# Later waits for the layer-0 q/k stores, half of the first loads behind them, and layer-1 values copied by VectorE

## The chip, the cores and the metric

The kernel runs on one core of a Trainium2 chip. The metric is the device time of one execution in microseconds (us). Before the change three runs gave 873.12, 875.32 and 875.49 us, a median of 875.32. The core has five engines that run their own instruction streams and meet only at semaphores: TensorE (PE in the profile, its weight loads PEld), VectorE (DVE), ScalarE (ACT), GpSimd (POOL) and SyncE (SP), which here only issues DMAs.

## The reference, cut to what matters

Two transformer layers over x of shape 8 images x 512 tokens x 128 channels, 16 heads of 8 channels each, all float32:

```
xn = layernorm(x)
x  = x + attn0(xn) + ffn0(xn)      # causal softmax attention with a gate per head; ffn0: token shift, sigmoid(r) * (relu(k)^2 W_v)
xn = layernorm(x)
x  = x + attn1(xn) + ffn1(xn)      # attn1: q, k with rotary and GELU, v = gelu(xn wkv + bkv) wv + bv
                                   # ffn1: (silu(gate) * up) down, each operand rounded to FP4 in blocks of 16
```

q and k enter the score matmuls as three bf16 parts (rounded, rest, rest of the rest), so that the products keep float32 accuracy.

## The kernel before

The program is a row of blocks. In each block every engine runs its own stream; at the end of a block all engines meet, and none begins the next one before all have come. The blocks are `layer0_front`, `attention` for layer 0, `layer_norm_stats` (short), `layer1_front` and `attention` for layer 1.

**layer0_front** loads x and the weights, makes the layer norm, q, k, v, the first FFN and sums over later tokens, one image (512 tokens) per pass, software-pipelined over NB + 2 = 10 passes. ScalarE, VectorE and GpSimd split q and k into the three bf16 parts in the tiles `qp` and `kp` (two buffers each, by image parity); GpSimd makes the last part of q (line 746) and so signals `q_split`, VectorE the last part of k (line 589). SyncE writes the parts to DRAM, to `q_img` and `k_img`, with three DMAs per image and side (`store_q`, line 156, and `store_k`, line 163), because the attention wants another layout: partitions hold 48 rows of a head. SyncE's order is: `store_k(n)`, then `store_q(n - 2)`. In pass n = 8, before `store_q(6)`, it issues the first loads of the attention: `load_quad` (line 171) for quads 0 to 3. A quad is four heads of an image, so there are 32 quads; each load is four DMAs of 96 KB into one of six buffers of `kh` and `qm`, and counts up the semaphore `qk_in` of that buffer. Behind the last `store_q(7)` SyncE waits for the late weights and then, in lines 269 to 271, for the landing of the stores of the last two images. Stores of image m are counted in one of three semaphores: image 0 has its own, and odd and even images the other two. Before a buffer of `qp` or `kp` is written again, ScalarE waits for the landing of the store of two images earlier (`round_k`, `round_q`), so only the stores of images 6 and 7 are still open at the end.

**attention** works on units, five per quad, in a ring of three PSUM slots. Matmuls of kind a (lines 849 and 861, the second adds the mask) make scores with queries on the partitions, VectorE reduces them to row maxima (line 978); GpSimd splits the maxima, TensorE turns them and ScalarE writes them as `nrows`; SyncE places them into `qm` (`place_max`, line 1198). Matmuls of kind b (line 878) make the scores again, transposed and less the maxima; ScalarE takes the exponential (line 1064), GpSimd masks, TensorE multiplies by the values (line 894). Kind a runs A_LEAD = 12 units ahead of kind b: at the start TensorE makes 12 units of kind a, which need quads 0, 1 and, from the eleventh unit on, quad 2; kind b begins when the first maxima have landed. SyncE's stream is: `place_max(0)`; then for each q `place_max(q + 1)` and `load_quad(q + 4)`.

**layer1_front** makes the second layer's q, k, v and the FP4 FFN, one image per pass (n from -1 to 8; image n + 1 is "ahead", n "here", n - 1 "behind"). Of the order of VectorE this matters: in a pass it quantizes x of image n + 1 (lines 1220 to 1228, and 1524, 1526), subtracts for the rest of k (line 1556), makes two rotated parts, scales h of image n, then `gated(n + 1, 0)` (line 1552: silu(gate) from SBUF times up from PSUM), rounding steps, `gated(.., 1)`, two rotated parts (line 1533), `add_h` (line 1544), `gated(.., 2)`, `subtract_h` (line 1548), `gated(.., 3)`, `add_down` (line 1565). TensorE may make the next gate/up product (`gate_up`, lines 1337 and 1338) only when the last `gated` has read PSUM (`h_tile`), and ScalarE makes `silu` (line 1458) out of it. ScalarE's order around the values is:

```
silu(n + 1, 2)
copy_values(n + 1)
if n + 2 < NB:
    copy_xt(n + 2)
silu(n + 1, 3)
```

`copy_values` (line 1462) moves the values of an image, 128 x 512 float32, from PSUM (`ps_lv`) into `v_all`. The latent matmul of the next image writes `ps_lv` and waits for it. GpSimd adds the rotated parts (`qc` line 1610, `kc` line 1616) and multiplies x and h by their block scales (line 1242; the one for h waits for `subtract_h`, signal `h_rounded`).

Of the kernel before, what the change touches and what calls it, by code (L numbers as in the profile page):

```python
# [14 lines left out]
P = 128  # L15
NB = 8
T = 512
# [51 lines left out]
def build(nc, a, out):  # L69
# [8 lines left out]
    with ctx:  # L78
# [22 lines left out]
        half = sb("half", [P, NB * TT, 6])  # L101
        qk_in = [sem(f"qk_in{i}") for i in range(IMAGES)]
# [6 lines left out]
        stats = sem("e_stats")  # L109
        layer0_front(nc, sem, a, x, ones, ident, tri, identb, amask, kh, rowb, colb, w0, w1, nlater, gpos, wy, wsc,  # L110
                     v_all, later, q_img, k_img, qm, qk_in, half, rot, wkv, bkv, wv)
        attention(nc, sem, 0, x, qm, kh, ident, identb, amask, w0[:, 3, :], gpos, nlater, v_all, later,
                  q_img, k_img, ones, qk_in, rowb, signals, half, stats, out)
# [3 lines left out]
                  q_img, k_img, ones, qk_in, rowb, signals, half, stats, out)  # L117
# [57 lines left out]
STORED = 16 * 3  # L175
PRELOADED = 4
# [16 lines left out]
def layer0_front(nc, sem, a, x, ones, ident, tri, identb, amask, kh, rowb, colb, w0, w1, nlater, gpos, wy, wsc,  # L193
                 v_all, later, q_img, k_img, qm, qk_in, half, rot, wkv, bkv, wv):
# [4 lines left out]
    with ExitStack() as c:  # L199
# [23 lines left out]
        qp, kp = sb("qp", [P, 2, 3, T], BF16), sb("kp", [P, 2, 3, T], BF16)  # L223
# [12 lines left out]
        q_stored, k_stored = [[sem(f"c_{k}_stored{e}") for e in range(3)] for k in "qk"]  # L236
        x_in = [sem(f"c_x_in{b}") for b in range(NB)]
        with nc.Block() as blk:  # L238
            @blk.sync
            def _(sp):  # L240
# [14 lines left out]
                for n in range(NB + 2):  # L255
                    if n < NB:
                        sp.wait_ge(s["k_split"], n + 1)
                        store_k(sp, k_img, n, kp[:, n % 2, :, :], k_stored[stored_by(n)])
                    if n == NB:
                        sp.wait_ge(s["consts"], 1)  # L260
                        sp.wait_ge(k_stored[2], STORED)
                        sp.wait_ge(q_stored[2], STORED)
                        for m in range(PRELOADED):
                            load_quad(sp, m, q_img, k_img, qm, kh, qk_in)
                    if n >= 2:
                        sp.wait_ge(s["q_split"], n - 1)
                        store_q(sp, q_img, n - 2, qp[:, n % 2, :, :], q_stored[stored_by(n - 2)])
                sp.wait_ge(s["late_in"], 96)
                for e in range(2):
                    sp.wait_ge(q_stored[e], stored_count(NB - 2 + e) + STORED)  # L270
                    sp.wait_ge(k_stored[e], stored_count(NB - 2 + e) + STORED)

# [518 lines left out]
def attention(nc, sem, layer, x, qm, kh, ident, identb, amask, wo, gpos, nlater, v_all, later, q_img, k_img, ones, qk_in, rowb, s,  # L791
              half, stats, out):

    L = f"a{layer}_"
    with ExitStack() as c:
# [22 lines left out]
        with nc.Block() as blk:  # L818
# [369 lines left out]
            def _(sp):  # L1188
# [11 lines left out]

                place_max(0)
                for q in range(QUADS):
                    if q + 1 < QUADS:
                        place_max(q + 1)
                    if q + PRELOADED < QUADS:
                        if q >= 2:
                            sp.wait_ge(s["b_filled"], base["b_filled"] + 5 * (q - 1))
                        load_quad(sp, q + PRELOADED, q_img, k_img, qm, kh, qk_in)
                    if layer == 1 and q % 4 == 0 and q >= 8:
                        store_out(q // 4 - 2)  # L1210
# [37 lines left out]
def layer1_front(nc, sem, a, x, rstd, shift, ident, rowb, colb, w1, wy, v_all, q_img, k_img, qm, kh, qk_in,  # L1248
                 rot, wkv, bkv, wv):

    with ExitStack() as c:
# [26 lines left out]
        with nc.Block() as blk:  # L1278
# [114 lines left out]
            def _(act):  # L1393
# [66 lines left out]
                def copy_values(m):  # L1460
                    act.wait_ge(s["v_mm"], m + 1)
                    nc.scalar.activation(v_all[:, m, :], ps_lv[:, :], ACT.Identity).then_inc(s["v_ready"], 1)

# [16 lines left out]
                for n in range(-1, NB + 1):  # L1480
# [21 lines left out]
                    if ahead:  # L1502
# [4 lines left out]
                        copy_values(n + 1)  # L1507
# [5 lines left out]
            def _(dve):  # L1513
# [53 lines left out]
                for n in range(-1, NB + 1):  # L1567
# [22 lines left out]
                    if ahead:  # L1590
                        gated(n + 1, 2)
# [90 lines left out]
```

## Time and profile before

| what | value |
|---|---|
| runs before, us | 873.12, 875.32, 875.49 (median 875.32) |
| the profiled execution, us | 875.39, its span from first to last instruction 873.7 |
| busy, us (share) | PE 713.4 (82%), DVE 691.1 (79%), ACT 538.6 (62%), POOL 432.1 (49%) |
| mean granted TensorE clock | 0.910 of full speed |
| layer0_front | 0 to 125.5 us |
| attention of layer 0 | 125.5 to 384.8 us |
| layer_norm_stats | 385.1 to 387.2 us |
| layer1_front | 387.5 to 610.2 us |
| attention of layer 1 | 610.5 us to the end |

A share of busy time is a mean over stages with different limits; the stage borders above are the first instructions after the engines met. "SPq" marks DMA issues in SyncE's queue: the time shown is that of issuing, and a DMA lands later. "[1.84 <-PE x]" at the end of a row of the timeline says how long the engine had been idle and what released it.

### The profile page before, as it was taken

Reading aid. Unit: us, or ns where it says so; the run is one execution under the profiler, and the core shown is the slowest. Engines: PE = TensorE matmul, PEld = TensorE weight load, DVE = VectorE, ACT = ScalarE, POOL = GpSimd, SP = SyncE. Lnnn points to the kernel's source line nnn. Section 1 sums busy time; section 2 is a strip of 40 time slices with the busy share of each in tenths; the row PEclk is TensorE's granted clock in tenths of the full one; section 3 lists DMA queues with packets and bytes.
Section 4 is the critical chain, followed back from the end, with each engine's and each line's share of the span. In section 5 each row is a group of like instructions: output and inputs, shape, how many; then the busy total and the mean of one; then the engine's idle time right before and its main releaser. Section 6 shows DMA issues by size and latency. Waiting matters only on the chain. (4 is left out here: it accounts for less than half of the span.)

```text
span 873.7 us, 23179 instructions
## 1 busy us (share of the span) xinstructions
PE 713.4 (82%) x9365; PEld 371.7 (43%) x9365; DVE 691.1 (79%) x1006; ACT 538.6 (62%) x822; POOL 432.1 (49%) x947
## 2 busy tenths in 40 slices
PE   3798617999999999967877777775699999999997
PEld 2565402444444444433344444444244444444443
DVE  5579728989888998755898888965888888888881
ACT  2677404777777777855564545541377777777775
POOL 2146534667666756622443444432256555655662
PEclk9999955999999999978798989877589999999998
DMA  7034460122222222000221201241022212222210
GB/s 218 37 109 145 169 193 24 55 58 59 58 58 58 58 59 57 4 1 1 72 73 72 73 13 61 73 145 72 21 58 59 70 44 66 70 70 58 70 34 26
DMA packets 62650, 59.48 MB, mean 68 GB/s; under 512 B 10160, under 2 KB 57808, under 8 KB 62544
## 3 DMA queue, kind: packets, MB, share of 16 engines
q1 hardware_dynamic: 61680, 56.95, 20.8%
q8 instruction: 75, 1.23, 0.6%
q10 hardware_dynamic: 864, 1.05, 0.4%
q14 instruction: 31, 0.25, 0.1%
HBM read 29.92 MB, written 27.26 MB: 65 GB/s over the span
## 5 line engine op out<-in xcount | busy, mean ns | idle before, releaser
L978 DVE TENSOR_REDUCE a_nmax<-a_ring 128x2 f32<-128x1024 f32 (+3 forms) x448 | 393.9, 913 | 44.7 <-PE a_ring L861 37.8
L1064 ACT ACTIVATE a_probs<-a_ring 128x1024 f32<-128x1024 f32 x320 | 325.6, 1021 | 104.2 <-PE a_ring L878 101.7
L1154 POOL TENSOR_SCALAR_AFFINE_SELECT a_probs<-a_probs 128x256 f32<-128x256 f32 (+1 forms) x448 | 190.4, 439 | 152.7 <-ACT a_probs L1064 152.0
L894 PE MATMUL a_ps_o<-a_probs,a_vh 128*25 128x256 f32 (+2 forms) x2560 | 189.7, 389 | 0.0
L849 PE MATMUL a_ring<-kh,qm 48*64 48x512 bf16 (+3 forms) x2048 | 135.1, 319 | 40.1 <-PEq L238 16.7
L878 PE MATMUL a_ring<-qm,kh 51*64 51x512 bf16 (+3 forms) x2048 | 135.0, 319 | 7.9 <-DMA qm<-a_nrows 6.3
L878 PEld LDWEIGHTS a_ring<-qm,kh 51*64 51x64 bf16 x2048 | 42.8, 105 | 110.3 <-issue 63.1
L849 PEld LDWEIGHTS a_ring<-kh,qm 48*64 48x64 bf16 x2048 | 53.1, 109 | 79.2 <-ACT a_probs L1064 30.6
L861 PE MATMUL a_ring<-amask,identb 64*64 64x128 bf16 (+2 forms) x1280 | 86.2, 239 | 0.0
L894 PEld LDWEIGHTS a_ps_o<-a_probs,a_vh 128*25 128x25 f32 x2560 | 53.9, 103 | 59.1 <-POOL a_probs L1154 17.1
L1458 ACT ACTIVATE f_act_g<-f_ps_g 128x352 f32<-128x352 f32 x32 | 14.8, 463 | 61.3 <-PE f_ps_u L1338 61.3
L861 PEld LDWEIGHTS a_ring<-amask,identb 64*64 64x64 bf16 x1280 | 39.9, 113 | 10.8 <-issue 0.5
L1346 PE MATMUL f_ps_h<-ident,f_hy 128*128 128x128 f32 (+1 forms) x96 | 19.2, 315 | 28.0 <-ACT f_ht L1470 14.6
L1322 PE MATMUL f_ps_r<-f_xt,w 128*128 128x512 f32 x64 | 41.7, 786 | 0.0
L1337 PE MATMUL f_ps_g<-f_wg,f_xqt 128*128 128x352 f32 x64 | 29.5, 547 | 13.8 <-DVE f_h L1552 13.7
L1072 ACT ACTIVATE a_nrows<-a_ps_w 48x128 bf16<-48x128 bf16 x64 | 16.7, 261 | 38.6 <-PE a_ps_w L906 36.9
L1552 DVE TENSOR_TENSOR f_h<-f_act_g,f_ps_u 128x352 f32<-128x352 f32 x32 | 16.5, 517 | 28.0 <-ACT f_act_g L1458 27.9
L1616 POOL TENSOR_TENSOR f_kc<-f_kc,f_ks 128x512 f32<-128x512 f32 x8 | 19.3, 2414 | 39.0 <-DVE f_ks L1533 39.0
L1242 POOL TENSOR_TENSOR f_xy<-f_xy,f_xsc 128x512 f32<-128x512 f32 x8 | 11.1, 1391 | 46.8 <-DVE f_xy L1526 46.8
L731 POOL TENSOR_TENSOR c_vsum<-v_all 128x128 f32<-128x128 f32 x8 | 3.7, 459 | 61.6 <-ACT v_all L433 61.6
L1028 DVE TENSOR_TENSOR x<-x,a_ring 128x512 f32<-128x512 f32 x16 | 11.0, 688 | 26.9 <-PE a_ring L930 26.9
L1127 POOL TENSOR_TENSOR a_nparts<-a_nmax,ones 128x16 bf16<-128x16 f32 x64 | 14.2, 221 | 36.5 <-DVE a_nmax L993 21.9
(233 smaller groups left out, 1163.8 us busy)
## 6 DMA issues: line engine op xcount, KB each, us to landing
kh<-k_img SPq DMA_DIRECT2D x128, 96.0 KB, 2.2
qm<-q_img SPq DMA_DIRECT2D x128, 96.0 KB, 2.2
k_img<-c_kp SPq DMA_DIRECT2D x8, 384.0 KB, 2.4
q_img<-c_qp SPq DMA_DIRECT2D x8, 384.0 KB, 3.3
q_img<-f_qp SPq DMA_DIRECT2D x8, 384.0 KB, 2.6
k_img<-f_kp SPq DMA_DIRECT2D x8, 384.0 KB, 3.1
x<-in_x SPq DMA_DIRECT2D x8, 256.0 KB, 7.4
k_img<-c_kp SPq DMA_DIRECT2D x8, 256.0 KB, 2.7
```

The source lines that it names most:

```text
L849: nc.tensor.matmul(ps[64 * half:64 * half + 64, r, at:at + (i + 1) * P], qm[rows, im, ab, i * P + 64 * half:i * P + 64 * half + 64], kh[ro ...
L861: last = nc.tensor.matmul(out, identb[rows, rows], mask, start=False, stop=True, skip_group_check=True)
L878: last = nc.tensor.matmul(ps[64 * half:64 * half + 64, r, at:at + T - j * P], kh[rows, im, ab, j * P + 64 * half:j * P + 64 * half + 64], ...
L894: last = nc.tensor.matmul(ps_o[32 * k:32 * k + OW + VW, c0:c1], vh[:, j, 8 * (m // 2 % 2) + 2 * k + m % 2, :], probs[:, m % 2, v, r, c0 + ...
L978: nc.vector.tensor_reduce(out, ins, AX.X, ALU.max, negate=True).then_inc(s["a_reduced"], 1)
L1064: nc.scalar.activation(probs[:, m % 2, v, :, :].rearrange("p r t -> p (r t)"), ring[:, SLOT["b", g], :, :].rearrange("p r t -> p (r t)"), ...
L1072: nc.scalar.activation(nrows[:, :], ps_w[0:48, 0:64].bitcast(BF16), ACT.Identity).then_inc(s["nrows_ready"], 1)
L1154: nc.gpsimd.affine_select(diagonal, diagonal, [[0, diagonal.shape[1]], [1, P]], ALU.is_ge, 0.0, base=0, channel_multiplier=-1).then_inc(s[ ...
L1322: nc.tensor.matmul(ps_r[k % 2][:, :], w1[:, k, :], xt[:, :], start=True, stop=True).then_inc(s["r_mm"], 1)
L1337: nc.tensor.matmul(ps_g[:, 0:INNER], xqt[:, t * P:t * P + P], wg[:, 0:INNER], start=True, stop=True)
L1346: done = nc.tensor.transpose(ps_h[0:w, k * P:k * P + P], hy[:, m % 2, t * INNER + at:t * INNER + at + w], ident[:, :])
L1616: nc.gpsimd.tensor_tensor(kc[:, :], kc[:, :], ks[:, :], ALU.add).then_inc(s["k_sum"], 1)
```

## The change

There are three edits. The waits for the stores of images 6 and 7 leave the end of `layer0_front`; SyncE has them in the attention of layer 0, ahead of the loads of the first quad of image 6 (q = 20) and of image 7 (q = 24). The tiles `qp` and `kp` and the store semaphores are for that made outside the block. Of the first four quads, two are loaded where four were, and quads 2 and 3 in the attention of layer 0, ahead of `place_max(0)`. And `copy_values` of `layer1_front` becomes a `tensor_copy` of VectorE, between `add_h` and `gated(.., 2)`.

```diff
@@ layer0_front, SyncE @@
                         sp.wait_ge(s["consts"], 1)
                         sp.wait_ge(k_stored[2], STORED)
                         sp.wait_ge(q_stored[2], STORED)
-                        for m in range(PRELOADED):
+                        for m in range(FIRST):            # FIRST = 2, PRELOADED = 4
                             load_quad(sp, m, q_img, k_img, qm, kh, qk_in)
                     if n >= 2:
                         sp.wait_ge(s["q_split"], n - 1)
                         store_q(sp, q_img, n - 2, qp[:, n % 2, :, :], q_stored[stored_by(n - 2)])
                 sp.wait_ge(s["late_in"], 96)
-                for e in range(2):
-                    sp.wait_ge(q_stored[e], stored_count(NB - 2 + e) + STORED)
-                    sp.wait_ge(k_stored[e], stored_count(NB - 2 + e) + STORED)
@@ attention, SyncE @@
+                if layer == 0:
+                    for m in range(FIRST, PRELOADED):
+                        load_quad(sp, m, q_img, k_img, qm, kh, qk_in)
                 place_max(0)
                 for q in range(QUADS):
...
                         if q >= 2:
                             sp.wait_ge(s["b_filled"], base["b_filled"] + 5 * (q - 1))
+                        n = q // 4 + 1
+                        if q % 4 == 0 and n >= NB - 2:
+                            for stored_to in late_stores:
+                                sp.wait_ge(stored_to[stored_by(n)], stored_count(n) + STORED)
                         load_quad(sp, q + PRELOADED, q_img, k_img, qm, kh, qk_in)
@@ layer1_front, ScalarE @@
                         silu(n + 1, 2)
-                        copy_values(n + 1)
                         if n + 2 < NB:
                             copy_xt(n + 2)
@@ layer1_front, VectorE @@
+                def copy_values(m):
+                    dve.wait_ge(s["v_mm"], m + 1)
+                    nc.vector.tensor_copy(v_all[:, m, :], ps_lv[:, :]).then_inc(s["v_ready"], 1)
...
                     if ahead:
+                        copy_values(n + 1)
                         gated(n + 1, 2)
                     if here:
                         subtract_h(n)
```

In layer 1 the attention is called with no late stores, and `layer1_front` still waits for its own stores at its end.

## Rows read from the trace of the kernel before

**Rows 1.** SyncE's DMA issues at the end of layer0_front, timeline (start, us, engine, line, what, count)
```profile
110.68 1.06 SPq L171 DMA_DIRECT2D kh<-k_img  x2
...
117.51 1.18 SPq L171 DMA_DIRECT2D qm<-q_img  x2
118.74 4.08 SPq L156 DMA_DIRECT2D q_img<-c_qp  x6
```

**Rows 2.** SyncE's waits from 100 to 126 us (us in total, times, longest)
```profile
SPq L270 <- DMA q_img<-c_qp: 2.1, 1, 2.1
```

**Rows 3.** Timeline: GpSimd's last work of the block, its first of the next
```profile
115.65 1.15 POOL L746 TENSOR_TENSOR c_qp<-c_qrest,c_qp 128x512 bf16<-128x512 f32 x1 [0.74 <-ACT c_qp L453]
...
125.53 1.43 POOL L1109 MEMSET a_vh<- 128x1600 f32 x1 [8.73 <-POOLq L238]
```

**Rows 4.** Timeline: the same border between layer1_front and its attention
```profile
609.49 0.69 DVE L1565 TENSOR_TENSOR x<-x,f_ps_d 128x512 f32<-128x512 f32 x1 [9.76 <-PE f_ps_d L1354]
610.46 1.43 POOL L1109 MEMSET a_vh<- 128x1600 f32 x1 [8.67 <-POOLq L1278]
```

**Rows 5.** Timeline, start of attention 0: eleventh unit, first maxima placed
```profile
136.04 0.64 PE L849 MATMUL a_ring<-kh,qm 48*64 48x512 bf16 x4 [0.38 <-DVE a_nmax L978]
...
138.56 6.21 SPq L1198 DMA_DIRECT2D qm<-a_nrows  x4
```

**Rows 6.** The loads of line 171, 100 to 150 us
```profile
DMA to landing us min/median/max: 2.1/2.3/3.4
```

**Rows 7.** Two passes of layer1_front by windows (us, busy by engine, clock, DMA)
```profile
494.40:520.50 26.10, 19.67 (x78) 11.62 (x78) 22.18 (x30) 13.25 (x29) 10.79 (x6) 0.87 0.17 61
520.50:545.50 25.00, 18.57 (x78) 11.12 (x78) 22.19 (x30) 13.25 (x29) 10.80 (x6) 0.93 0.18 64
```

**Rows 8.** Timeline of layer1_front where image 4's values are copied, four engines
```profile
500.98 1.62 DVE L1544 TENSOR_TENSOR f_hy<-f_hy,f_hp 128x1408 f32<-128x1408 f32 x1
501.14 2.58 POOL L1616 TENSOR_TENSOR f_kc<-f_kc,f_ks 128x512 f32<-128x512 f32 x1 [4.84 <-DVE f_ks L1533]
...
502.51 0.52 DVE L1552 TENSOR_TENSOR f_h<-f_act_g,f_ps_u 128x352 f32<-128x352 f32 x1
502.94 2.26 DVE L1548 TENSOR_TENSOR f_hy<-f_hy,f_hp 128x1408 f32<-128x1408 f32 x1
503.08 0.86 PE L1337 MATMUL f_ps_g<-f_wg,f_xqt 128*128 128x352 f32 x2 [1.40 <-DVE f_h L1552]
...
504.57 0.46 ACT L1458 ACTIVATE f_act_g<-f_ps_g 128x352 f32<-128x352 f32 x1 [1.84 <-PE f_ps_u L1338]
505.12 0.51 DVE L1552 TENSOR_TENSOR f_h<-f_act_g,f_ps_u 128x352 f32<-128x352 f32 x1
505.28 2.59 POOL L1242 TENSOR_TENSOR f_hy<-f_hy,f_hsc 128x1408 f32<-128x1408 f32 x1 [1.56 <-DVE f_hy L1548]
505.56 0.68 DVE L1565 TENSOR_TENSOR x<-x,f_ps_d 128x512 f32<-128x512 f32 x1
...
506.86 1.04 DVE L1222 TENSOR_SCALAR f_xsc<-f_xam 128x32 f32<-128x32 f32 x1
```

**Rows 9.** Line 1222 for x in layer1_front: duration min/median/max in ns
```profile
L1222 DVE TENSOR_SCALAR f_xsc<-f_xam x8: 182/1046/1050, 389.9 to 558.0; 128x32 f32<-128x32 f32 x8
```

**Rows 10.** Timeline, layer0_front: a one-input VectorE operation that reads PSUM
```profile
112.02 0.81 DVE L595 TENSOR_SCALAR c_qf<-c_ps_q,c_qscale,c_qbias 128x512 f32<-128x512 f32 x1 [3.73 <-POOL c_qp L746]
```

**Rows 11.** Timeline of layer1_front: the passes of image 0, 1 and 7
```profile
405.51 0.52 DVE L1552 TENSOR_TENSOR f_h<-f_act_g,f_ps_u 128x352 f32<-128x352 f32 x1 [0.72 <-ACT f_act_g L1458]
...
432.04 0.52 DVE L1552 TENSOR_TENSOR f_h<-f_act_g,f_ps_u 128x352 f32<-128x352 f32 x1 [1.12 <-ACT f_act_g L1458]
...
433.19 0.43 DVE L1222 TENSOR_SCALAR f_xsc<-f_xam 128x32 f32<-128x32 f32 x1
...
583.60 0.52 DVE L1552 TENSOR_TENSOR f_h<-f_act_g,f_ps_u 128x352 f32<-128x352 f32 x1 [1.13 <-ACT f_act_g L1458]
...
587.10 1.23 DVE L1556 TENSOR_TENSOR f_krest<-f_kf,f_kp 128x512 f32<-128x512 f32 x1 [2.38 <-ACT f_kp L1447]
```

More of the change, by code:

```diff
@@ L101, in build @@
         half = sb("half", [P, NB * TT, 6])
+        qp, kp = sb("qp", [P, 2, 3, T], BF16), sb("kp", [P, 2, 3, T], BF16)
         qk_in = [sem(f"qk_in{i}") for i in range(IMAGES)]
@@ L109, in build @@
         stats = sem("e_stats")
+        q_stored, k_stored = [[sem(f"c_{k}_stored{e}") for e in range(3)] for k in "qk"]
         layer0_front(nc, sem, a, x, ones, ident, tri, identb, amask, kh, rowb, colb, w0, w1, nlater, gpos, wy, wsc,
-                     v_all, later, q_img, k_img, qm, qk_in, half, rot, wkv, bkv, wv)
+                     v_all, later, q_img, k_img, qm, qk_in, half, rot, wkv, bkv, wv, qp, kp, q_stored, k_stored)
         attention(nc, sem, 0, x, qm, kh, ident, identb, amask, w0[:, 3, :], gpos, nlater, v_all, later,
-                  q_img, k_img, ones, qk_in, rowb, signals, half, stats, out)
+                  q_img, k_img, ones, qk_in, rowb, signals, half, stats, out, (q_stored, k_stored))
         layer_norm_stats(nc, sem, half, stats, rstd, shift)
@@ L116, in build @@
         attention(nc, sem, 1, x, qm, kh, ident, identb, amask, w1[:, 4, :], gpos, nlater, v_all, later,
-                  q_img, k_img, ones, qk_in, rowb, signals, half, stats, out)
+                  q_img, k_img, ones, qk_in, rowb, signals, half, stats, out, ())
 def layer_norm_stats(nc, sem, half, stats, rstd, shift):
@@ L175 @@
 STORED = 16 * 3
+FIRST = 2
 PRELOADED = 4
@@ L193, in layer0_front @@
 def layer0_front(nc, sem, a, x, ones, ident, tri, identb, amask, kh, rowb, colb, w0, w1, nlater, gpos, wy, wsc,
-                 v_all, later, q_img, k_img, qm, qk_in, half, rot, wkv, bkv, wv):
+                 v_all, later, q_img, k_img, qm, qk_in, half, rot, wkv, bkv, wv, qp, kp, q_stored, k_stored):
     DH = D // 2
@@ L222, in layer0_front @@
         qrest, krest = sb("qrest", [P, T]), sb("krest", [P, T])
-        qp, kp = sb("qp", [P, 2, 3, T], BF16), sb("kp", [P, 2, 3, T], BF16)
         r, kr, ka = sb("r", [P, T]), sb("kr", [P, T]), sb("ka", [P, T])
@@ L235, in layer0_front @@
         s = {k: sem("c_" + k) for k in names}
-        q_stored, k_stored = [[sem(f"c_{k}_stored{e}") for e in range(3)] for k in "qk"]
         x_in = [sem(f"c_x_in{b}") for b in range(NB)]
@@ L791, in attention @@
 def attention(nc, sem, layer, x, qm, kh, ident, identb, amask, wo, gpos, nlater, v_all, later, q_img, k_img, ones, qk_in, rowb, s,
-              half, stats, out):
+              half, stats, out, late_stores):
     L = f"a{layer}_"
@@ L1458, in silu @@
                     nc.scalar.activation(act_g[:, t % 2, :], ps_g[:, 0:INNER], ACT.Silu).then_inc(s["silu_ready"], 1)
-                def copy_values(m):
-                    act.wait_ge(s["v_mm"], m + 1)
-                    nc.scalar.activation(v_all[:, m, :], ps_lv[:, :], ACT.Identity).then_inc(s["v_ready"], 1)
                 def copy_h(m, t):
```

## The prediction

> **What bounds the kernel now.** The change touches two places, so I read those two and not the whole. First the page's busy shares: no engine is busy throughout, so each stage has its own limit. Then the timeline around the end of the first block, all engines. There the limit is SyncE's queue. GpSimd's last instruction, the third part of q for image 7, ends at 115.65 + 1.15 = 116.80, and its next comes at 125.53 [rows 3]; the other engines have stopped before that. SyncE is issuing meanwhile: eight pairs of loads from 110.68 to 118.69, then the six DMAs of the last two q stores from 118.74 to 122.82 [rows 1]. By the waits of its queue it then stands 2.1 us for the landing of the last q store [rows 2], and 0.6 us later (125.53 less 124.92) the attention begins. So from 116.80 on nobody computes, and the 8.7 us are: 1.9 us of loads still being issued, 4.1 us of stores, 2.1 us of landing, 0.6 us of meeting.
>
> Second, the passes of the second layer's front, by windows. A pass takes 25.0 or 26.1 us with VectorE busy for 22.2 of them, the fuller engine by far (TensorE 18.6 to 19.7, ScalarE 13.25); the longer pass is the one with the lower granted clock, 0.87 against 0.93 [rows 7]. This speaks against the third edit, which gives VectorE an instruction more and takes one from an engine that has time. But busy time in a row counts instructions that stand. The timeline of one pass [rows 8] shows two that do. `subtract_h` (line 1548) takes 2.26 us where `add_h` of the same shape and inputs takes 1.62. GpSimd's add of line 1616 starts at 501.14 beside `add_h` and ends at 503.72; 2.26 less 1.62 puts the true start of `subtract_h` at about 503.6, when that add ends. And line 1222, on 32 columns, takes 1.04 us where it can take 0.18 [rows 9]: it ends at 507.90, when GpSimd's scaling of h (505.28 + 2.59 = 507.87) has ended. So two VectorE instructions per pass wait for GpSimd inside their own duration, 0.64 and 0.86 us long. Whether added VectorE work costs anything depends on whether it falls ahead of these.
>
> **Edit 1 and 2: the end of the first block.** Removed: four waits at the end (the landing, 2.1 us) and four of the eight pairs of loads ahead of the stores. Eight pairs took 8.0 us [rows 1], so four take 4.0 and SyncE is free for `store_q(6)` at 110.68 + 4.0 = 114.7. Three issues of a q store are half of 4.08, 2.04 us: free at 116.7. `store_q(7)` needs GpSimd's part, which comes at 116.80 [rows 3]; so now GpSimd is what is late, by 0.1, and the issues end at 116.85 + 2.04 = 118.9. The wait for the late weights is long met. Then the engines meet: 0.28 us at the other border (609.49 + 0.69 = 610.18 to 610.46 [rows 4]) and 0.61 at this one [rows 1 to 3], which came behind four more waits. Between these bounds I take the middle, 0.45, as the border is the same and the waits are fewer: the attention begins at 119.35 instead of 125.53. Rounded, 6.1 us are gained (5.9 to 6.3 by the two bounds).
>
> What this moves: eight more DMAs at the head of SyncE's stream in the attention. They take 4.0 us, 119.4 to 123.4, ahead of `place_max(0)`. That was issued 13.0 us after the block began (138.56 less 125.53 [rows 5, 3]), so now at 132.4: 9 us of room. Quad 2 is first needed by the eleventh unit, 10.5 us after the beginning (136.04 [rows 5]), so at 129.9. Its four issues end at 121.4; the slowest landing of this line was 3.4 us [rows 6]; with the data of the last store ahead of it (2.1 us of landing left [rows 2]) it is there by 127. Quad 3 comes 2 us later and is needed five units later. Cost nothing; without that cover each us of lateness would be one of the time. The new waits at q = 20 and 24 stand ahead of two loads and the `place_max` behind them, but the stores that they ask for were issued some 150 us earlier: nothing.
>
> **Edit 3: the values on VectorE.** Eight copies of 128 x 512 from PSUM leave ScalarE. That gains nothing: the `silu` behind it had been idle 1.84 us for TensorE [rows 8], and this is in turn waiting for `gated(.., 2)` (1.40 us). The copy's price on VectorE is not in the trace. From below, 0.43 us, the step from 502.51 to 502.94 of an operation on 352 columns that reads PSUM [rows 8]; from above, 0.81 us, a scaling of 512 columns out of PSUM with two pointer operands [rows 10]. Nearest is line 1565, 512 columns with one input from PSUM: 0.68 recorded, less 0.08 of overlap with the next (as between 502.94 + 2.26 and 505.12): 0.60. I take 0.60.
>
> The Trainium skill (VectorE: DVE Perf Modes, The TRN2 errata) gives a PSUM to SBUF copy as 120 + 512 cycles at 0.96 GHz, by which an estimate is 0.66 us; the forecast would be higher by about 0.1 us.
>
> Now put it into rows 8. The copy runs at 502.51 (its matmuls are done), `gated(.., 2)` at 503.11 to 503.54, `subtract_h` asks at 503.54 and still waits to 503.6: it ends at 505.2 as before. GpSimd's scaling of h starts at 505.28 as before and ends at 507.87. The other branch is later: TensorE's gate/up, `silu` and `gated(.., 3)` hang on `gated(.., 2)` by 505.12 - 502.51 = 2.61 us, so `gated(.., 3)` comes at 505.72, 0.60 late, then `add_down` and the reduction, and line 1222 is reached at 507.46 instead of 506.86. It had to wait to 507.9 anyway. It now stands 0.26 us instead of 0.86, and ends when it did. So in such a pass the copy costs 0. Five of eight passes are such: 1046 ns is the median of line 1222's eight durations [rows 9].
>
> The other three: image 0 has the idle time itself (0.72 us ahead of `gated(0, 2)` [rows 11]): 0. Image 1: there `gated(.., 3)` waits 1.12 us for `silu` and line 1222 takes only 0.43, so 0.25 of standing absorbs 0.25 of 0.60: +0.35. Image 7: the chain goes `gated(7, 3)` at 583.60, where VectorE waits on `silu`, and then by ScalarE to line 1556 at 587.10, which waited 2.38 us for ScalarE [rows 11]; nothing of GpSimd's lies between: +0.6. Together +0.95 us.
>
> Why the copy itself does not stand: the `gated` at 502.51 reads PSUM and one tile in SBUF and takes its usual 0.52 us in the middle of GpSimd's add, while `subtract_h`, with both inputs in SBUF, waits [rows 8]. The Trainium skill has this as a rule (SBUF — State Buffer, Who interferes with whom): VectorE and GpSimd share a port pair as an exclusive lock, and a VectorE instruction with at most one SBUF input outside the 2-port modes does not contend. This trace agrees, with 2.26 against 1.62 us; if the copy were to lock too, the sum would be that of the third rival.
>
> **The sum.** It is made against the profiled execution, 875.39 us (span 873.7, 1.7 around it), which is 0.07 above the median of 875.32. 875.39 - 6.1 + 0.95 = 870.2 us.
>
> **The rivals.** (a) The copy at its full price. If line 1222 or `subtract_h` does not absorb what I say, seven passes pay 0.60: 875.39 - 6.1 + 4.2 = 873.5. For it: VectorE is the fullest engine of the passes [rows 7]. Against: both waits end with a GpSimd instruction to 0.1 us [rows 8].
>
> (b) The meeting of the engines still lasts until the last store has landed. Then 2.1 us and the longer 0.61 come back: 872.5. For it: no border in this trace has been passed with an open store. Against: the wait is recorded at line 270, which goes [rows 2].
>
> (c) Slower: the copy takes what `subtract_h` takes and so stands behind GpSimd's add. Its place is 502.51 to 503.6, so it ends at 504.2. `gated(.., 2)` then is 1.7 us late, `subtract_h` 1.05, GpSimd's scaling of h 1.05, and line 1222 ends 1.05 late in five passes: 5.3; image 1 pays 1.4, image 7 1.7. 875.39 - 6.1 + 8.4 = 877.7, and with a copy of 0.8 instead of 0.6 us, 879.1. It decides from a recorded copy of some 1.7 us. For it: this is how a small one-input instruction behaves at line 1222. Against: that one reads SBUF, the copy PSUM.
>
> (d) The clock. TensorE waits 1.40 us ahead of line 1337 now [rows 8], and 2.0 with the copy; where the granted clock falls there, `gated(.., 3)` waits 1.1 us for `silu`, as in images 1 and 7 [rows 11]. If that happened in all five quiet passes each would lose 1.2 + 0.6 - 0.86, about 0.9: 875.39 - 6.1 + 0.95 + 4.6 = 874.8. The other way, everything behind the first block comes 6 us earlier, and one or two passes may change from 26.1 to 25.0 [rows 7] or back.
>
> **How the numbers follow.** The forecast 0.70 (868.0 to 872.0 with its own bounds: 0.2 on the meeting, 0.3 on the copy in two passes, two passes of clock to either side), (a) 0.11, (b) 0.06, (c) 0.05, (d) 0.08. The time is that of the likeliest, 870.2. The range is 868.0 to 873.5, which takes in (a) and (b). A measurement of this kernel tells 0.3% from no change, 2.6 us: faster means under 872.7. That is the forecast, (b) in half its cases, and part of (a) with a cheaper copy or a kinder clock: 0.78. Same 0.17: the rest of (a) and (b), (d), and half of (c). Slower 0.05: the rest of (c) and a little of (d).
>
> **What would show it.** In the timeline after: two pairs of issues per quad, so four pairs of line 171 from 110.7, line 156 for image 7 from 116.9, and GpSimd's memset of the attention at 119.2 to 119.6 (near 122 would be (b)). The eleventh unit still 10.5 us after the start and `place_max(0)` 13.0. In a quiet pass a copy of about 0.7 us recorded, `subtract_h` down from 2.26 to about 1.65, line 1222 from 1.04 to about 0.45, and the pass still 25.0 or 26.1; the distance of the block's first to last instruction 222.7 + 0.95. A copy of 1.7 us would be (c), an idle time at `gated(.., 3)` of 1.7 us in every pass (d), a `subtract_h` that ends 0.6 later (a). What would make it wrong most simply is a change of granted clock in either attention, which no row here bounds.

## The result, and the profile after

The changed kernel takes 866.47 us in the median of 13 runs (860.42 to 869.37), the kernel before 874.78 in 13 runs beside it (871.73 to 875.49). The ratio is 0.9896, with a 95% interval of 0.9875 to 0.9918: faster by 8.3 us between the medians (9.1 by the ratio), where 5.1 were forecast. The forecast's range began at 868.0. The 13 times of the changed kernel fall into two groups, five from 860.4 to 862.7 and eight from 866.4 to 869.4; the profiled execution, 860.42 us with a span of 858.7, is of the lower one.

Set stage against stage, the two profiled executions differ by 15.0 us (875.39 less 860.42), and this is where:

| stretch | before | after | difference |
|---|---|---|---|
| start to GpSimd's last instruction of the first block | 116.80 | 115.78 | -1.0 |
| from there to the first instruction of attention 0 | 8.73 | 2.89 | -5.8 |
| attention 0, to the first instruction of the layer norm statistics | 259.61 | 259.57 | 0.0 |
| statistics and front of layer 1, to attention 1 | 225.32 | 217.21 | -8.1 |
| attention 1, to the end of the span | 263.24 | 263.25 | 0.0 |

The first row is scatter: over all fourteen profiles of this document that stretch takes 115.4 to 116.8 us, and with the first block unchanged it took 115.36 too. The two attentions are the same, which rules out the change of clock there that the forecast had named as its simplest way to be wrong. The second row is the border. Its lines in the timeline of the changed kernel answer to [rows 1, 3]:

```profile
113.71 4.13 SPq L158 DMA_DIRECT2D q_img<-qp  x6
...
114.63 1.15 POOL L744 TENSOR_TENSOR qp<-c_qrest,qp 128x512 bf16<-128x512 f32 x1 [0.74 <-ACT qp L451]
...
118.67 1.43 POOL L1107 MEMSET a_vh<- 128x1600 f32 x1 [2.89 <-POOLq L239]
...
131.70 1.65 SPq L1196 DMA_DIRECT2D qm<-a_nrows  x2
```

GpSimd stands 2.89 us where it stood 8.73. SyncE's last three issues begin at 115.81 and end at 117.85, and 0.82 us later the attention begins. The waits of SyncE's queue in the changed kernel show what is late now, and the landing (line 270 in [rows 2]) has gone:

```profile
SPq L158 <- POOL qp L744: 0.4, 1, 0.4
```

The first maxima are placed at 131.70, 13.0 us after the attention began, and the eleventh unit starts at 129.19, 10.5 us after it, both just as before [rows 5]: the eight loads ahead of them cost nothing.

The large difference is in the front of layer 1, where the forecast had +0.95. Here are lines of one pass of the changed kernel, 23.60 us long, from its timeline; they answer to [rows 8]:

```profile
467.43 0.69 DVE L1552 COPY v_all<-f_ps_lv 128x512 f32<-128x512 f32 x1
468.03 0.52 DVE L1556 TENSOR_TENSOR f_h<-f_act_g,f_ps_u 128x352 f32<-128x352 f32 x1
468.46 1.67 DVE L1548 TENSOR_TENSOR f_hy<-f_hy,f_hp 128x1408 f32<-128x1408 f32 x1
468.60 0.86 PE L1342 MATMUL f_ps_g<-f_wg,f_xqt 128*128 128x352 f32 x2 [1.99 <-DVE f_h L1556]
469.30 1.29 PE L1343 MATMUL f_ps_u<-f_wu,f_xqt 128*128 128x352 f32 x2
470.51 1.92 PE L1321 MATMUL f_ps_lv<-f_xt,wkv 128*32 128x512 f32 x2
471.12 0.52 DVE L1556 TENSOR_TENSOR f_h<-f_act_g,f_ps_u 128x352 f32<-128x352 f32 x1 [0.99 <-ACT f_act_g L1463]
472.87 0.18 DVE L1227 TENSOR_SCALAR f_xsc<-f_xam 128x32 f32<-128x32 f32 x1
478.33 0.66 PE L1314 MATMUL f_ps_t<-ident,f_xy 128*128 128x128 f32 x4 [1.48 <-POOL f_xy L1247]
478.82 1.88 PE L1327 MATMUL f_ps_r<-f_xt,w 128*128 128x512 f32 x4
480.54 0.76 PE L1342 MATMUL f_ps_g<-f_wg,f_xqt 128*128 128x352 f32 x2
```

VectorE does nearly what was forecast: a copy of 0.69 us, `subtract_h` 1.67 instead of 2.26, line 1222 (now 1227) down to 0.18 instead of 1.04. About 0.45 was forecast there; it is 0.18 because `gated(.., 3)` comes 3.09 us behind `gated(.., 2)` and not 2.61. What was not forecast is TensorE. The transposes of quantized x take 0.66 us, the four matmuls behind them 1.88, and gate/up 0 begins 2.21 us after the first transpose. The same three lines of the kernel before, in the pass ahead of that of [rows 8]:

```profile
488.25 1.12 PE L1309 MATMUL f_ps_t<-ident,f_xy 128*128 128x128 f32 x4 [2.39 <-POOL f_xy L1242]
489.15 3.03 PE L1322 MATMUL f_ps_r<-f_xt,w 128*128 128x512 f32 x4
492.02 0.76 PE L1337 MATMUL f_ps_g<-f_wg,f_xqt 128*128 128x352 f32 x2
```

The same work on the same shapes took 3.77 us from first transpose to gate/up 0. That is the granted clock, for most of it at its lower level, 1.2 GHz, against 2.4 in the changed kernel. In the passes of 26.1 us, with a mean clock of 0.87, the lower level lasts longer, and the same stretch takes 4.33 us (513.18 to 517.51). In the changed kernel the lower level is there too, but earlier: in the second half of gate/up 3, the product that `gated(.., 3)` reads (1.29 us against 0.76), and in the latent matmul behind it (1.92 against about 1.04). By windows, one line per pass from one `gated(.., 2)` to the next (us, length, busy by engine, granted clock, DMA), two passes of the kernel before and then two of the changed one:

```profile
477.60:502.50 24.90, 18.50 (x78) 11.12 (x78) 22.16 (x30) 13.22 (x29) 10.76 (x7) 0.93 0.18 64
502.50:528.60 26.10, 19.67 (x78) 11.62 (x78) 22.18 (x30) 13.25 (x29) 10.78 (x7) 0.87 0.17 61
```

```profile
444.30:468.00 23.70, 18.32 (x78) 10.60 (x78) 20.96 (x31) 12.86 (x27) 10.27 (x7) 0.93 0.18 66
491.60:515.00 23.40, 18.32 (x78) 10.61 (x78) 21.08 (x31) 12.98 (x27) 10.32 (x7) 0.93 0.19 68
```

Note that the mean clock of a window is 0.93 in a pass of 24.9 us and in one of 23.4. What counts is not how much of a pass runs at the lower level, but which instructions. Busy time of VectorE fell by 1.1 to 1.2 us per pass though it has an instruction more: its two stands inside instructions are gone (0.59 and 0.86 us), less the 0.69 of the copy; the rest, 0.44 us, is in the two rounding steps of h beside GpSimd's `qp`, 0.89 and 1.73 us before and 1.29 and 0.89 now.

By the starts of `gated(.., 2)` the front's difference lies here (us; the front is from its first instruction to the memset of attention 1; the last two columns are two more profiles of the changed kernel, which come up below):

| part of the front | before | after | again | third |
|---|---|---|---|---|
| first instruction to `gated(1, 2)` | 40.69 | 39.93 | 40.08 | 41.87 |
| pass of image 1 | 23.37 | 23.72 | 23.73 | 23.37 |
| passes of images 2 to 6 | 128.18 | 121.96 | 121.59 | 126.06 |
| `gated(7, 2)` to the end | 30.68 | 29.20 | 29.44 | 29.20 |
| the front | 222.92 | 214.81 | 214.84 | 220.50 |

The first row says little: it lies between 38.7 and 42.1 us over the fourteen profiles, whichever engine copies.

### The profile page after: what moved, and what is told of

Read it like the earlier page. It is cut to its first block and busy times, and to the rows that moved or that the text cites. A ratio compares the mean times of both kernels' runs of the same rounds, so it can differ in the third digit from the quotient of the medians.

```text
span 858.7 us, 23179 instructions
## 1 busy us (share of the span) xinstructions
PE 706.9 (82%) x9365; PEld 369.2 (43%) x9365; DVE 686.7 (80%) x1014; ACT 535.1 (62%) x814; POOL 430.5 (50%) x947
## 5 line engine op out<-in xcount | busy, mean ns | idle before, releaser
L1342 PE MATMUL f_ps_g<-f_wg,f_xqt 128*128 128x352 f32 x64 | 27.7, 515 | 17.9 <-DVE f_h L1556 17.7
L1351 PE MATMUL f_ps_h<-ident,f_hy 128*128 128x128 f32 (+1 forms) x96 | 19.2, 315 | 24.9 <-ACT f_ht L1471 14.5
L1327 PE MATMUL f_ps_r<-f_xt,w 128*128 128x512 f32 x64 | 36.4, 697 | 0.0
```

Source lines behind the costliest of these rows:

```text
L1327: nc.tensor.matmul(ps_r[k % 2][:, :], w1[:, k, :], xt[:, :], start=True, stop=True).then_inc(s["r_mm"], 1)
L1342: nc.tensor.matmul(ps_g[:, 0:INNER], xqt[:, t * P:t * P + P], wg[:, 0:INNER], start=True, stop=True)
L1351: done = nc.tensor.transpose(ps_h[0:w, k * P:k * P + P], hy[:, m % 2, t * INNER + at:t * INNER + at + w], ident[:, :])
```

## The experiments

Two questions were open. Why is the front of layer 1 faster? Theory C: the copy delays `gated(.., 2)`, TensorE idles 2.0 us instead of 1.4 ahead of gate/up 3, the clock falls there, and is up again when the critical transposes come. Rival S: everything behind the border lies 6 us earlier, and so the clock's stretches fall elsewhere. Rival R: ScalarE's relief or the order of VectorE helps. And how do the two edits at the border share their gain?

Passes below are distances between starts of `gated(.., 2)` of images 1 to 7 (six distances); the pass of image 1 begins with `gated(1, 2)`. The front is 222.9 us before.

**The border alone.** ScalarE copies the values again.

```diff
-                        copy_values(n + 1)          # VectorE, ahead of gated(n + 1, 2)
+                        copy_values(n + 1)          # ScalarE, behind silu(n + 1, 2), as before
```

> The two edits at the end of the first block alone; the values are copied by ScalarE again, as before. Theory C (clock): the changed kernel's second-layer front is 8 us shorter because the copy on VectorE delays gated(.., 2), TensorE then idles 2.0 instead of 1.4 us, its granted clock falls there and no longer in the matmuls between the transposes of x and gate/up. By it this kernel keeps passes of 24.9 to 26.1 us and a second-layer front of about 222.9 us, and gains only the 6 us of the border: about 868.8. Rival S (shift): the clock's stretches lie elsewhere because everything behind the border comes 6 us earlier, whoever copies; then the front of layer 1 is about 215 us here too, and the time near that of the changed kernel, 861 to 867.

Measured: 870.19 us (868.5 to 871.81, 5 runs), ratio 0.9936 with 0.9914 to 0.9957. Passes 23.37, 26.00, 24.95, 26.13, 25.02, 26.15; before they were 23.37, 25.97, 24.94, 26.12, 25.01, 26.14. The front is 223.2 us. Two passes by windows:

```profile
447.80:473.80 26.00, 19.56 (x78) 11.57 (x78) 22.20 (x30) 13.26 (x29) 10.80 (x7) 0.87 0.17 61
473.80:498.80 25.00, 18.51 (x78) 11.11 (x78) 22.24 (x31) 13.31 (x29) 10.84 (x7) 0.93 0.18 64
```

The passes are those of the kernel before to 0.03 us, with the front beginning 4.0 us earlier (its attention 0 took 2.0 us more in this profile). That is less than the 6.9 us of the changed kernel; the copy one place later, below, closes this gap.

**The copy alone,** on the kernel before.

> The kernel before with the third edit alone: VectorE copies the values of layer 1. Theory C: passes of 23.4 to 23.7 us, transposes of x 0.66 us and the rotated parts behind them 1.88 us (1.12 and 3.0 to 3.6 before), a second-layer front of about 215 to 217 us, and a time of 866 to 869. Rival S: front 223 to 224 us, time 875 to 876.

Measured: 867.82 us (866.99 to 872.9, 7 runs), ratio 0.9943 with 0.9918 to 0.9967. Passes 23.72, 23.74, 23.58, 23.38, 26.20, 25.06, front 215.7 us: those of the changed kernel (23.72, 23.74, 23.60, 23.38, 26.19, 25.05). The third edit makes the front short, without the border. Its times fall into two groups as well, five from 867.0 to 868.9 and two at 872.6 and 872.9.

**The copy one place later.** It is still VectorE's, but no longer delays `gated(.., 2)`.

```diff
-                        copy_values(n + 1)
                         gated(n + 1, 2)
+                        copy_values(n + 1)
```

> The changed kernel with VectorE's copy of the values one place later, behind gated(.., 2) and ahead of subtract_h, so that gated(.., 2) and the gate/up matmul behind it are not delayed, while ScalarE is relieved just the same. Theory C: TensorE idles 1.4 us ahead of the fourth gate/up, the clock falls later, in the rotated parts ahead of gate/up 0, and passes are 24.9 to 26.1 us again: front about 222.5 us, time about 868.5. Rival R (relief): what helps is that ScalarE's or VectorE's order is better with the copy gone from ScalarE; then passes are 23.4 us or shorter, time 861 to 867.

Measured: 868.77 us (867.15 to 872.73, 10 runs), ratio 0.9940 with 0.9925 to 0.9956. Passes 23.37, 25.85, 24.88, 26.09, 25.00, 26.14, front 221.3. From its timeline:

```profile
469.88 0.68 DVE L1552 COPY v_all<-f_ps_lv 128x512 f32<-128x512 f32 x1
...
470.01 0.86 PE L1342 MATMUL f_ps_g<-f_wg,f_xqt 128*128 128x352 f32 x2 [1.40 <-DVE f_h L1556]
470.48 1.66 DVE L1548 TENSOR_TENSOR f_hy<-f_hy,f_hp 128x1408 f32<-128x1408 f32 x1
...
473.79 1.04 DVE L1227 TENSOR_SCALAR f_xsc<-f_xam 128x32 f32<-128x32 f32 x1
...
480.12 1.12 PE L1314 MATMUL f_ps_t<-ident,f_xy 128*128 128x128 f32 x4 [2.39 <-POOL f_xy L1247]
...
481.02 2.97 PE L1327 MATMUL f_ps_r<-f_xt,w 128*128 128x512 f32 x4
```

ScalarE is relieved just the same, and the long passes are back: TensorE idles 1.40 us at gate/up 3 and 2.39 ahead of the transposes, which run at the lower level. Rival R falls, and the ratio is that of the border alone (0.9936). Rival S falls too: this front begins 6.6 us earlier than before, 0.3 us from where the changed kernel's does, and has the long passes, while the copy alone has the short ones with its front only 1.5 us earlier. The front is 1.9 us shorter than in the border's profile, but 1.6 of that lies ahead of `gated(1, 2)`. The copy here fills the 0.6 us in which `subtract_h` would stand (1.66 against 2.26), so it is free, and it brings nothing.

**Extra work only.** The kernel before, where VectorE is given a memset that nobody needs.

```diff
+                        nc.vector.memset(dump[:, :], 0.0)
                         gated(n + 1, 2)
```

> The kernel before with nothing taken away and one VectorE instruction added: a memset of 128 x 512 float32 into an unused tile, ahead of gated(.., 2) in each pass of the second layer's front. ScalarE still copies the values. If the delay of gated(.., 2) is what makes the changed kernel's passes short (theory C), this pure extra work makes the kernel faster: passes of 23.4 to 23.8 us where they were 24.9 to 26.1, at least in images 2 to 5, front 214 to 217 us, time 866 to 869. Rival: the copy itself or its place matters, and an added instruction costs 0 to 0.55 us in seven passes: time 874.7 to 878.5.

Measured: 871.54 us (869.74 to 873.14, 10 runs), ratio 0.9972 with 0.9955 to 0.9988. Passes 23.61, 23.38, 23.37, 26.33, 25.06, 26.24, front 219.5. An instruction was added, none removed, and the kernel is 0.28% faster. Its timeline shows the pattern of the changed kernel:

```profile
451.03 0.48 DVE L1592 MEMSET f_dump<- 128x512 f32 x1
451.43 0.46 DVE L1553 TENSOR_TENSOR f_h<-f_act_g,f_ps_u 128x352 f32<-128x352 f32 x1
451.94 0.86 PE L1338 MATMUL f_ps_g<-f_wg,f_xqt 128*128 128x352 f32 x2 [1.88 <-DVE f_h L1553]
453.70 1.92 PE L1317 MATMUL f_ps_lv<-f_xt,wkv 128*32 128x512 f32 x2
...
461.56 0.66 PE L1310 MATMUL f_ps_t<-ident,f_xy 128*128 128x128 f32 x4 [1.50 <-POOL f_xy L1242]
462.05 1.88 PE L1323 MATMUL f_ps_r<-f_xt,w 128*128 128x512 f32 x4
```

The gain is less than expected (866 to 869), because three of six passes fall back to 25 to 26 us, against two with the copy.

Taken together: in the five profiles in which nothing is put ahead of `gated(.., 2)` (before, the border alone, the copy one place later, and the waits alone and the loads alone below) all 25 passes of images 2 to 6 take 24.85 to 26.15 us. In the five in which it is delayed and no matmuls are added (the changed kernel three times, the copy alone, the memset) 12 of 25 take 23.4 to 23.7. That the delay makes the short passes is shown; how many of them keep the pattern varies, and with it the size. Not shown is the last link, that it is TensorE's longer idle time at gate/up 3 that brings the clock down there: no run changed that idle time alone.

**The clock held by other means.** The kernel before, with eight matmuls whose results nobody uses in the idle time ahead of the transposes. They write the PSUM bank that the transposes overwrite.

```diff
+                        if behind:
+                            for _ in range(8):
+                                nc.tensor.matmul(ps_t[:, 0:P], ident[:, :], ident[:, :], start=True, stop=True)
                         transpose_xq(n + 1)
```

> The kernel before with eight extra matmuls of 128 columns on the identity, results unused, ahead of the transposes of quantized x in each pass from image 2 on, in the 2.4 us in which TensorE is idle there. They change no other engine's work. Theory C: the clock doesn't fall there, transposes 0.6 us and rotated parts 1.9 us, passes 23.4 to 23.7 us for the six passes with the filler, front 214 to 216, time 866 to 869. Rivals S and R: passes stay at 24.9 to 26.1 us and the time at 874 to 876, or longer by what the extra matmuls delay.

Measured: 861.8 us (859.84 to 862.61, 4 runs), ratio 0.9848 with 0.9825 to 0.9871. Passes 23.81, then five of 23.38; front 209.9.

```profile
484.77 1.95 PE L1376 MATMUL f_ps_t<-ident 128*128 128x128 f32 x16
487.32 0.66 PE L1309 MATMUL f_ps_t<-ident,f_xy 128*128 128x128 f32 x4 [0.60 <-POOL f_xy L1242]
487.82 1.88 PE L1322 MATMUL f_ps_r<-f_xt,w 128*128 128x512 f32 x4
489.54 0.76 PE L1337 MATMUL f_ps_g<-f_wg,f_xqt 128*128 128x352 f32 x2
```

TensorE does 1.95 us more per pass, its idle time ahead of the transposes falls from 2.39 to 0.60, and 2.22 us lie between the first transpose and gate/up 0, as in the changed kernel. This one edit is worth more than the whole change, about 13 us. It was expected at 866 to 869, with a front 7 to 9 us shorter. The passes came as expected, 10.8 us shorter together, which is already more than that front allowed; another 2.3 us lie behind `gated(7, 2)`, where gate/up 3 of image 7 is now at the upper level too.

**The waits alone** at the border, and **the loads alone.** In the first, `FIRST` is 4 and no load is in the attention; in the second the four waits stay at the end of the block. Both copy on ScalarE.

> Only the waits at the end of the first block are moved; all four quads are still loaded ahead of the stores and ScalarE copies the values. SyncE ends its issues as before, 6.0 us behind GpSimd's last instruction, and the meeting takes 0.8 us as in the changed kernel: GpSimd idles 6.8 us there instead of 8.7, a gain of 1.9. If the meeting lasted until the stores have landed, it would idle 8.7 as before.

> Only the second half of the first loads is moved behind the stores; SyncE still waits for the landing of the last stores at the end of the first block, and ScalarE copies the values. SyncE's issues end 2.1 us behind GpSimd's last instruction, the landing takes 2.1 and the meeting 0.6 to 0.8: GpSimd idles 4.8 to 5.0 us at the border (8.7 before, 2.9 in the changed kernel). So of the 5.8 us of the two edits the loads bring some 3.8 and the waits the rest.

One execution each; the reading rests on the border in the timeline. First the waits alone, then the loads alone:

```profile
118.47 4.11 SPq L158 DMA_DIRECT2D q_img<-qp  x6
123.03 1.43 POOL L1107 MEMSET a_vh<- 128x1600 f32 x1 [6.50 <-POOLq L239]
```

```profile
113.89 4.25 SPq L158 DMA_DIRECT2D q_img<-qp  x6
...
121.28 1.43 POOL L1110 MEMSET a_vh<- 128x1600 f32 x1 [5.25 <-POOLq L239]
```

GpSimd's idle time at the border is 8.73 us before, 6.50 with the waits moved, 5.25 with the loads moved, 2.89 with both. So the waits are worth 2.2 to 2.4 us (1.9 expected) and the loads 3.5 to 3.6 (3.8 expected), and they add. In the first the meeting took 0.45 us (122.58 to 123.03), in the changed kernel 0.82; why they differ is open. Their whole times, 874.92 and 868.74 us, are single executions and say less; the first shows why. Its attention 0 took 261.5 us instead of 259.6, and that of the border alone 261.6: the clock came up later at its start. Windows of 6 us, beginning 22 and 28 us into attention 0, of the border alone and then of the changed kernel:

```profile
141.61:147.61 6.00, 5.92 (x77) 2.21 (x69) 4.76 (x7) 4.24 (x6) 4.53 (x12) 0.50 0.17 47
147.61:153.61 6.00, 5.65 (x98) 2.35 (x93) 4.62 (x6) 3.55 (x5) 3.40 (x11) 0.81 0.13 39
```

```profile
140.67:146.67 6.00, 5.92 (x89) 2.30 (x85) 5.17 (x7) 4.26 (x7) 4.64 (x12) 0.63 0.16 45
146.67:152.67 6.00, 5.65 (x117) 2.58 (x116) 5.50 (x9) 4.57 (x6) 4.00 (x13) 1.00 0.13 38
```

**The two groups of times.** The changed kernel, unchanged, twice more.

> The changed kernel once more, unchanged, because its 13 times fall into two groups, 860.4 to 862.7 and 866.4 to 869.4 us. If the profiled execution falls into the upper group, theory C expects that its second-layer front has more passes of 25 to 26 us than the two of the first profile (four or more), with the border and the attentions as before. Rival: the passes are the same and the attentions or the first block are longer.

> The changed kernel a third time, to catch an execution of the upper group (866.4 to 869.4). If it falls there, theory C expects more passes of 25 to 26 us in the second layer's front; the rival expects longer attentions or a longer first block. If it falls into the lower group again, the cause stays open.

The first came at 861.15 us, in the lower group, with two passes over 25 us and a front of 214.8, as in the first profile. The second came at 866.47, in the upper group: passes 23.37, 23.37, 26.32, 25.06, 26.23, 25.08, four over 25 us, front 220.5. The border (2.73 us) and the attentions were as in the others. From its timeline, the pass in which it changes:

```profile
470.22 0.86 PE L1342 MATMUL f_ps_g<-f_wg,f_xqt 128*128 128x352 f32 x2 [1.99 <-DVE f_h L1556]
471.60 1.04 PE L1321 MATMUL f_ps_lv<-f_xt,wkv 128*32 128x512 f32 x2
...
479.72 1.12 PE L1314 MATMUL f_ps_t<-ident,f_xy 128*128 128x128 f32 x4 [1.79 <-POOL f_xy L1247]
480.63 3.62 PE L1327 MATMUL f_ps_r<-f_xt,w 128*128 128x512 f32 x4
```

TensorE idled 1.99 us at gate/up 3 as in the pass shown above, but the clock stayed up there, and fell 9.5 us later on the critical transposes. So of the 5.7 us of front between this profile and the first, the two long passes more make 3.7 (4.1 in images 2 to 6, less 0.35 in image 1), and the stretch ahead of `gated(1, 2)`, 41.87 against 39.93 us, makes 1.9. Before it happens, each short pass has a little less of the lower level at gate/up 3: in the first profile `gated(.., 3)` follows `gated(.., 2)` by 3.81, 3.23, 3.09, 2.79 and then 2.55 us (in the last gate/up 3 is all at 2.4 GHz), and the pass that begins with the last is a long one. It need not be gate/up 3 itself: in two short passes it was at the upper level, and the latent matmul behind it at the lower one (1.91 us at 448.23 in the third profile, 1.79 at 545.37 in the second). In the second profile the last pass is short again, behind two long ones.

**Both together.** The changed kernel with six of the extra matmuls; the border's edits with ScalarE's copy and eight; and the latter with 18 in image 1's pass as well.

> The changed kernel with six extra 128-column matmuls ahead of the transposes of quantized x in the passes from image 2 on. Theory C: no pass loses clock on the chain any more, all from image 2 on 23.4 to 23.8 us, front 210 to 212, time 855 to 858, and one group of times only. If the copy's place and the filler hinder each other, or the extra matmuls delay the transposes: 858 to 862.

> The two edits at the first block's end, ScalarE copies the values, and eight extra 128-column matmuls ahead of the transposes of quantized x from image 2 on. Theory C: the gains add, 861.8 of the filler on the kernel before less 5.8 for the border: 855 to 857, better than the changed kernel with the filler (859.2), because gated(.., 2) is not delayed and the fourth gate/up keeps its clock. If the copy on VectorE has a gain of its own: 858 to 861.

> As f2_filler_front, with 18 extra matmuls in the pass of image 1 too, where TensorE idles 4.25 us ahead of the transposes and the rotated parts take 3.6 us. Theory C: that pass's gate/up 0 comes 1.5 to 1.7 us earlier, so 1 to 1.7 us less than f2_filler_front: 854 to 856. If image 1's pass is not on the chain there: the same as f2_filler_front.

| kernel | median us (range, runs) | ratio to before | front of layer 1, us |
|---|---|---|---|
| changed, with six | 859.2 (857.55 to 860.1, 4) | 0.9820 (0.9791 to 0.9848) | 213.8 |
| border, ScalarE copies, eight | 854.61 (853.78 to 856.4, 4) | 0.9780 (0.9750 to 0.9810) | 208.6 |
| the same, 18 for image 1 | 854.31 (852.08 to 856.42, 4) | 0.9769 (0.9739 to 0.9799) | 209.4 |

One pass of the second kernel by windows:

```profile
468.20:491.60 23.40, 18.73 (x94) 12.05 (x94) 21.78 (x30) 13.30 (x29) 10.32 (x7) 1.00 0.19 68
```

The clock is 1.00 over the pass, and the pass takes the same 23.4 us as the short ones of the changed kernel with 0.93: then it is no longer bound by TensorE's clock. Its gain adds to that of the border (861.8 less 5.8 is 856.0, 854.6 measured). With the copy on VectorE, and six extra matmuls instead of eight, it is 4.6 us slower, and outside the 855 to 858 that theory C had expected. Of the 5.2 us between the two fronts, 2.6 lie ahead of `gated(1, 2)`; 0.9 are in the pass of image 6 and 2.15 behind `gated(7, 2)`, where gate/up 3 still meets the lower level (`gated(.., 3)` 3.8 us behind `gated(.., 2)`). That the third edit loses once the clock is held is suggested by this, not shown: the two kernels differ in the number of extra matmuls too. More matmuls ahead of image 1's transposes shorten the distance from `gated(0, 2)` to `gated(1, 2)` from 22.7 to 20.7 us, but the time does not tell the two kernels apart; in its one profile the clock was lower up to 9.7 us into the front, and again in one later pass, where it fell on the eight unused matmuls themselves: they took 3.53 us instead of 1.95, and the pass 24.2. These kernels beat both that were compared.

## Why the prediction was wrong

The direction was right, the size was not: -8.3 us between the medians where -5.1 was forecast, and the measured time lies 1.5 us below the range.

The border: right. 6.1 us forecast, 5.84 measured, and the issues of `store_q(7)` released by GpSimd as said. The missing 0.3 us are the meeting, which took 0.82 us where the forecast took 0.45, above its own bound of 0.61. Its two halves, and that the moved loads are free, held. Rival (b), a meeting that lasts until the stores have landed, is refuted: SyncE's last issue ends at 117.85 and the attention begins at 118.67, less than the 2.1 us that the landing took before.

The copy on VectorE: right in its duration (0.60 as a step, 0.60 measured, 467.43 to 468.03) and in its place in the port's wait. `subtract_h` was forecast at 1.65 and took 1.67. In the two passes of the changed kernel that kept the old pattern (images 5 and 6 of the first profile) line 1227 took 0.49 and 0.50 us, as forecast, and the passes 26.19 and 25.05 us where such passes took 26.12 to 26.14 and 24.94 to 25.01: there the copy costs some 0.05 us. Rivals (a) and (c) are refuted by this. That a PSUM copy doesn't stand behind GpSimd agrees with the rule of the Trainium skill (SBUF — State Buffer, Who interferes with whom): here the copy takes 0.69 us at 467.43, in the middle of GpSimd's add (466.07 to 468.65). The `subtract_h` behind it, with two SBUF inputs, took 2.26 us when it was reached 0.8 us before that add ended, and takes 1.67 now, reached 0.2 us before it.

What failed is the term of the third edit, +0.95 us for all passes, and in it one assumption: that TensorE's clock stays where it was when one engine is late by 0.6 us, so that the five quiet passes cost 0. Measured the front is -8.1 us in the lower group of times and -2.4 in the upper (225.3 before, 222.9 in the third profile, statistics included). The quiet passes, 0 in the forecast, gave -6.2 and -2.1. Image 7, +0.6 in the forecast, gave -1.5 in both, as its gate/up 3 is at the upper level now (`gated(7, 3)` 2.55 us behind `gated(7, 2)`, 3.82 before). Image 1, +0.35 in the forecast, gave +0.35 and 0. The rest, -0.8 and +1.2, lies ahead of `gated(1, 2)`. The median is of the upper group: -5.8 at the border and -2.4 here are its -8.3 but for 0.1. Rival (d) saw the place, TensorE's 1.4 us of idle time growing to 2.0 ahead of gate/up 3, and that the clock falls there. It had the sign wrong. It added the price of a slow gate/up 3 (about 0.9 us per pass) and left the rest of the pass as it was, though that rest already contained a lower clock in a far dearer place: 1.56 us between the transposes and gate/up 0 in the passes of 25 us and 2.1 in those of 26, on the chain in every pass from image 2 on. The clock fell once per pass in both kernels; the copy moved it from the dear place to one where gate/up 3, the latent matmul and the first rotated parts have room. The saving of 1.34 us in the pass shown (24.94 less 23.60) is 1.56, and 0.38 up to the transposes, less the 0.60 of the copy.

The trace of before had shown this. In image 1's pass `gated(.., 3)` waited 1.12 us for `silu` [rows 11], that is, gate/up 3 ran at the lower level. The transposes that followed took 0.66 us, and that pass, from 428.2 to 451.6, was 23.4 us long where the five behind it took 24.9 to 26.1:

```profile
428.80 1.54 PE L1337 MATMUL f_ps_g<-f_wg,f_xqt 128*128 128x352 f32 x2 [0.74 <-DVE f_h L1552]
430.13 1.38 PE L1338 MATMUL f_ps_u<-f_wu,f_xqt 128*128 128x352 f32 x2
431.44 1.92 PE L1316 MATMUL f_ps_lv<-f_xt,wkv 128*32 128x512 f32 x2
433.29 2.04 PE L1322 MATMUL f_ps_r<-f_xt,w 128*128 128x512 f32 x4
...
438.90 0.66 PE L1309 MATMUL f_ps_t<-ident,f_xy 128*128 128x128 f32 x4 [1.13 <-POOL f_xy L1242]
```

I used that pass for a price of +0.35 and didn't ask why it was shorter than those behind it. I had also read the two lengths of [rows 7] as a swing of one or two passes to either side, and gave it 2 us of range; the passes of images 2 to 6 alone were worth 2.1 to 6.6.

Rival S and rival R were refuted by the runs above. What stays open is what decides, in the changed kernel, at which pass it falls back to the long form: in one profile after four short passes, in another after two. TensorE's idle time at gate/up 3 does not decide it alone, as it was 1.99 to 2.00 us with the clock falling and with the clock staying up. The profiles differ at the front's start, where the first rotated parts took 1.98 us in the lower group's two profiles and 3.74 in the upper's; but they took 3.04 with the copy alone, which had four short passes. No experiment was made on it.

## What to carry to other kernels

Where an engine's clock falls in every pass, find the instructions that it falls on, in each kind of pass, and ask whether they are on the chain; a delay elsewhere can move it, for better or worse, and by more than the delay. If some passes of the same work are shorter than others, explain these first: they show what the long ones could be. And idle time of TensorE just ahead of a critical run of matmuls is worth filling with matmuls that nobody needs: here eight of them per pass saved 13 us, more than both edits at the border and the moved copy together. They help only while they run at the upper level themselves; where the clock fell on them, in one pass, it took 24.20 us instead of 23.38.

## What the runs showed of the hardware

- TensorE at 1.2 and 2.4 GHz: the four rotated matmuls of 128x512 take 3.62 us wholly at the lower level and 1.88 at the upper, the four transposes 1.12 and 0.66. At the transposes of quantized x the level was the lower one in all 26 passes with 2.39 or 2.40 us of idle time ahead of them, and in all 13 with 1.79 to 1.91. It was the upper one in all 13 with 1.30 to 1.50, and in these it had been lower just before, at gate/up 3 or in the matmuls right behind it; the idle time is shorter there because these matmuls ended later. With 0.60 us, filled by unused matmuls, it was the upper one in five passes of one kernel and five of another; in a third such kernel it was also upper at the transposes, but once lower just ahead of them, on the unused matmuls (3.53 us instead of 1.95).
- A 128x512 float32 copy from PSUM by VectorE takes 0.68 to 0.69 us recorded, 0.60 to the next instruction, and runs beside a GpSimd operation without waiting for it. ScalarE took 0.59 for the same.
- A DMA store need not have landed when the engines meet at a block's end (0.82 us after the last issue here, where the landing had taken 2.1), and loads that were issued behind the 0.8 MB of `store_q(7)` in the same queue were in time 10.5 us later.
